# ViT tower with routed experts: setup loads reordered, clearing stores released from the setup's end, last scatters dealt out differently, slot table joined inside the expert stage

**Profile.** How to read it: one execution, slowest core, us unless ns; L and a number is a source line. 1 busy time by engine, 2 the same in 40 slices (tenths; PEclk the granted TensorE clock), 3 DMA queues, 4 the chain that set the end, 5 groups by cost and what they waited for, 6 DMA issues and landing times. The chain is left out here.

```text
span 4901.1 us, 101268 instructions
## 1 busy us (share of the span) xinstructions
PE 4476.3 (91%) x33408; PEld 3411.3 (70%) x33408; DVE 3386.5 (69%) x6503; ACT 2951.4 (60%) x4762; POOL 3005.0 (61%) x2508
## 2 busy tenths in 40 slices
PE   4999999989999998998998999864999999999998
PEld 3666666656666666665666666534999999999997
DVE  3787788878787887887887788752555555555554
ACT  1788888878887887887887788861222222222221
POOL 1566667767766776776776676754555555555553
PEclk9999999999999999999999999976999999999999
DMA  3332323322323232332323232302233233232222
GB/s 94 63 77 56 78 64 69 74 59 54 79 56 73 57 79 54 71 62 54 79 57 75 54 76 56 74 17 78 45 63 62 44 62 62 45 62 44 46 46 33
DMA packets 185692, 300.84 MB, mean 61 GB/s; under 512 B 38180, under 2 KB 158246, under 8 KB 171942
## 3 DMA queue, kind: packets, MB, share of 16 engines
q1 hardware_dynamic: 127910, 228.02, 21.1%
q0 software_dynamic: 57344, 67.41, 8.8%
HBM read 170.80 MB, written 123.21 MB: 60 GB/s over the span
## 5 line engine op out<-in xcount | busy, mean ns | idle before, releaser
L1638 ACT ACTIVATE h_f<-h_ps 128x512 f32<-128x512 f32 x512 | 305.4, 599 | 998.7 <-PE h_ps L1606 981.1
L1290 POOL TENSOR_TENSOR zb<-z_sb,b 128x512 f32<-128x512 f32 x512 | 545.9, 1066 | 540.2 <-DVE z_sb L1037 528.1
L1012 DVE TENSOR_REDUCE rmax<-b_ps 128x2 f32<-128x512 f32 x1024 | 700.5, 684 | 253.9 <-PE b_ps L613 247.8
L1540 POOL DMA_INDIRECT out<-eo,out_id x256 | 430.8, 1683 | 514.0 <-DMA out<-eo,out_id 324.0
L1294 POOL TENSOR_TENSOR u_sb<-zb,z_sb 128x512 f32<-128x512 f32 x512 | 651.5, 1272 | 117.6 <-POOL zb L1290 96.6
L1037 DVE TENSOR_SCALAR z_sb<-raw_ps 128x1024 int32<-128x1024 int32 x512 | 621.7, 1214 | 29.8 <-PE raw_ps L639 29.8
L861 ACT ACTIVATE p_sb<-sh_ps 128x1024 f32<-128x1024 f32 x512 | 521.3, 1018 | 160.6 <-PE sh_ps L639 151.4
L1618 PE MATMUL o_ps<-w_hi,ht_hi 128*128 128x256 f32 x2048 | 581.4, 284 | 0.0
L1618 PE MATMUL o_ps<-w_lo,ht_hi 128*128 128x256 f32 x2048 | 576.7, 282 | 0.0
L1618 PE MATMUL o_ps<-w_hi,ht_lo 128*128 128x256 f32 x2048 | 576.0, 281 | 0.0
L881 ACT ACTIVATE g_sb<-u_sb 128x1024 f32<-128x1024 f32 x512 | 541.2, 1057 | 16.2
(11 more groups left out here) (172 smaller groups left out, 10250.0 us busy)
## 6 DMA issues: line engine op xcount, KB each, us to landing
qk_dram<-qkp SPq DMA_DIRECT2D x384, 128.0 KB
q_stack<-qk_dram SPq DMA_DIRECT2D x384, 128.0 KB
k_stack<-qk_dram SPq DMA_DIRECT2D x64, 384.0 KB
xb<-in_x SPq DMA_DIRECT2D x64, 256.0 KB, 3.6
k_stack<-qk_dram SPq DMA_DIRECT2D x64, 256.0 KB
x_dram<-x SPq DMA_DIRECT2D x64, 256.0 KB, 2.6
out<-h SPq DMA_DIRECT2D x64, 256.0 KB, 4.1
w_raw<-in_w_experts SPq DMA_DIRECT2D x8, 2048.0 KB, 8.4
```

Source lines behind the costliest of these rows:

```text
L1012: dve.tensor_reduce(rmax[:, slot(h), :], b_ps[:, :].rearrange("p (l m) -> p l m", l=2), AX, ALU.max)\
L1290: pool.tensor_tensor(zb[:, :], z_sb[b][:, 1, :], b8[:, h:h + 1].broadcast_to((P, 512)), ALU.add)\
L1540: pool.indirect_dma_start(out=out, out_offset=bass.IndirectOffsetOnAxis(ap=out_id[q.b][:, j:j + 1], axis=0), in_=eo[q.b][:, j, :], in_offs ...
```

**Old kernel.**

| what | us |
|---|---|
| median of three runs | 4896.12 |
| the profiled execution itself | 4902.86 |
| its span | 4901.1 |
| PE / DVE / ACT / POOL busy in the span | 4476.3 / 3386.5 / 2951.4 / 3005.0 |
| setup: 23 loads issued by SyncE, about 0.5 each | 0.82 to 12.35 |
| setup: `k_stack`, `q_stack` pad fills on DVE, two each | 3.47 and 1.76 |
| clearing stores issued | 18.57 to 29.00 |
| first matmul of the tower | 37.16 |
| POOL, from one indirect store to the next at the tower's end | 1.27 |
| last indirect store of the tower | 3330.31 to 3331.28 |
| expert 0: high parts on ACT, 8 pieces | 3365.12 to 3369.38 |
| expert 0: low parts on POOL, 8 pieces | 3367.43 to 3377.24 |
| first matmul of the experts | 3377.62 |

**Task.**

```python
# x: 64 batches of 256 tokens, 256 wide
h = tok(x)                                    # windowed exp-weighted mixer, then a layer norm
h = h + attention(layernorm(h))               # 16 heads of 16; softmax and Cauchy weights, averaged
# routed feed-forward on the 16384 tokens t = layernorm(h)
logits = t @ wg                               # 8 experts
idx1, idx2 = the two largest of each token;   g1, g2 = their gates over their sum
loc1 = tokens earlier in line for idx1
loc2 = tokens earlier in line for idx2 + count of all first choices of that expert
f1 = idx1 * C + loc1;  f2 = idx2 * C + loc2   # dropped where loc >= C; C = 4096
disp[f1], disp[f2] = t
eo = gelu(disp @ w_gate[e]) @ w_down[e]
out = h + g1 * eo[f1] + g2 * eo[f2]
```

**Patch.** It has four parts. (1) In the setup ten loads go first, then the first two inputs, then the other constants, which get a semaphore of their own; VectorE waits for the ten only. The fills of the two stacks' pad rows move from VectorE to GpSimd, one after another. (2) The setup no longer waits for the clearing stores, nor are they held back until the loads have landed; their landing is waited for in the tower, before the first write over their source tiles. (3) The last eight steps scatter 3, 3, 1, 2, 2, 2, 1, 1 batches in place of 2, 2, 2, 2, 2, 2, 2, 1. (4) The stage that joins the tables is gone; its instructions stand at the head of the expert stage. There ScalarE issues the load of expert 0's weights, SyncE that of expert 1's behind the table, and GpSimd splits expert 0's low parts before the first gathers.

```diff
+EARLY = 10
@@ scattered_in
-    first = nb - 15 + 2 * (i.c - (nb - 4))
-    return [Batch(n) for n in range(first, min(first + 2, nb))]
+    first, count = {nb - 4: (nb - 15, 3), nb - 3: (nb - 12, 3), nb - 2: (nb - 9, 1), nb - 1: (nb - 8, 2), nb: (nb - 6, 2),
+                    nb + 1: (nb - 4, 2), nb + 2: (nb - 2, 1), nb + 3: (nb - 1, 1)}[i.c]
+    return [Batch(n) for n in range(first, first + count)]
@@ tower_program
             tower(nc, g)
-            finish_routes(nc, g)
         experts(nc, g)
@@ tower, setup, sync (the list `loads` has out_w, beta and t moved into its first ten)
-                for dst, src in loads:
+                for dst, src in loads[:EARLY]:
                     sp.dma_start(dst, src, allow_slow_non_contiguous=True).then_inc(s_w, 16)
-                sp.wait_ge(s_w, 16 * len(loads))
+                for b in range(2):
+                    sp.dma_start(xb[b][0:64, :], x[b:b + 1].rearrange("a c m -> (a c) m")).then_inc(x_in[b], 16)
+                for dst, src in loads[EARLY:]:
+                    sp.dma_start(dst, src, allow_slow_non_contiguous=True).then_inc(s_wb, 16)
                 sp.wait_ge(s_z, 1)
...
-                sp.wait_ge(s_zd, 32 + 32 * (PAD * dm // (P * 1024)))
+                sp.wait_ge(s_wb, 16 * (len(loads) - EARLY))
@@ tower, setup, gpsimd
+                pool.wait_ge(s_c1, 2)
+                for b in range(2):
+                    pool.memset(k_stack[b][96:128, :, :], 1.0).then_inc(s_k, 1)
+                    pool.wait_ge(s_k, 2 * b + 1)
+                    pool.memset(q_stack[b][96:128, :, :], 0.0).then_inc(s_k, 1)
+                    pool.wait_ge(s_k, 2 * b + 2)
@@ tower, setup, vector
-                    fills += [(xb[b][64:65, :], 1.0), (k_stack[b][96:128, :, :], 1.0), (q_stack[b][96:128, :, :], 0.0)]
+                    fills += [(xb[b][64:65, :], 1.0)]
...
-                dve.wait_ge(s_w, 16 * (12 + 5 + len(rows)))
+                dve.wait_ge(s_w, 16 * EARLY)
@@ tower, sync
-                load_x(Batch(0))
-                load_x(Batch(1))
                 turns(sp, nb, step, ahead=4)
@@ tower, scalar: qk_bias; gpsimd: remainder has the same with pool
+                    if n.reg is None and n.c == 0:
+                        act.wait_ge(s_zd, 32 + 32 * (PAD * dm // (P * 1024)))
@@ experts, sync
-                load_weights(0, 0)
+                sp.wait_ge(r_counts, 1)
+                for e in range(ne):
+                    n = sp.value_load(n1i[0:1, e:e + 1], min_val=0, max_val=cap)
+                    base = e * 2 * cap
+                    sp.dma_start(slot_dram[0][bass.ds(n + base, cap), :].rearrange("(a m) o -> a (m o)", a=16),
+                                 slot_dram[1][base:base + cap, :].rearrange("(a m) o -> a (m o)", a=16)).then_inc(r_joined, 16)
+                sp.wait_ge(r_joined, 16 * ne)
+                for e in range(ne):
+                    base = e * 2 * cap
+                    sp.dma_start(slots[:, e, :, :].rearrange("p j o -> p (j o)"),
+                                 slot_dram[0][base:base + cap, :].rearrange("(p j) o -> p (j o)", p=P)).then_inc(r_table, 16)
                 load_weights(1, 1)
@@ experts, gpsimd
+                for piece in range(pieces):
+                    pool.wait_ge(w_hi_ready, piece + 1)
+                    split_low(0, bass.ds(piece, 1))
+                pool.wait_ge(r_table, 16 * ne)
                 for ahead in range(2):
                     locate_rows(First(), ahead + 1)
                     for j in range(4):
                         gather_row(First(), ahead + 1, j)
-                for piece in range(pieces):
-                    pool.wait_ge(w_hi_ready, piece + 1)
-                    split_low(0, bass.ds(piece, 1))
@@ experts, scalar
+                act.dma_start(w_raw[0][:, :, :], w_experts[0:1].rearrange("a p k n -> (a p) k n")).then_inc(w_in[0], 16)
                 act.wait_ge(w_in[0], 16)
@@ experts, vector
+                dve.tensor_scalar(n1f[:, :], filled[:, 0, :], float(cap), None, ALU.min).then_inc(r_least, 1)
+                dve.wait_ge(r_least, 1)
+                dve.tensor_copy(n1i[:, :], n1f[:, :]).then_inc(r_counts, 1)
+                dve.wait_ge(r_table, 16 * ne)
```

More of the change, by code:

```diff
@@ L193, in tower_program @@
         g.update(passed=passed, scat_out=scat_out, rows_in=rows_in, out_added=out_added, ident=ident, slots=slots)
[L194 to L201, removed]
-            finish_routes(nc, g)
+        filled = keep("filled", [P, 2, ne])
+        g.update(filled=filled)
+        tower(nc, g)
         experts(nc, g)
@@ L332, in tower @@
         b_bf = b_ps[:, :].bitcast(BF16)
+        x_in = [sem(f"x_in{b}") for b in range(2)]
         s_w = sem("s_w")
+        s_wb = sem("s_wb")
         s_c0 = sem("s_c0")
@@ L341, in tower @@
         s_i = sem("s_i")
+        s_k = sem("s_k")
         with nc.Block() as block:
@@ L350, in _ @@
                     (mask_sb[:, :, :], g["mask_t"].rearrange("(s p) t -> p s t", p=P)),
+                    (outw_sb[:, :, :], out_w.rearrange("(k p) n -> p k n", p=P)),
+                    (beta_sb[:, :], g["beta"].partition_broadcast(P)),
+                    (t_sb[:, :], g["t_par"].partition_broadcast(P)),
                     (wg_sb[:, :, :], wg.rearrange("(k p) e -> p k e", p=P)),
@@ L353, in _ @@
                     (bqk[:, 2:4], g["bk"].rearrange("(m p) -> p m", p=P)),
-                    (beta_sb[:, :], g["beta"].partition_broadcast(P)),
-                    (t_sb[:, :], g["t_par"].partition_broadcast(P)),
                 ]
                 loads += [(w[:, :, :], d.rearrange("(k p) n -> p k n", p=P)) for w, d in
-                          ((outw_sb, out_w), (wqa, g["wq_t"]), (wka, g["wk_t"]), (wva, g["wv_t"]), (woa, g["wo_t"]))]
+                          ((wqa, g["wq_t"]), (wka, g["wk_t"]), (wva, g["wv_t"]), (woa, g["wo_t"]))]
                 loads += [(r[:, :], g[k].partition_broadcast(P)) for k, r in rows.items()]
-                for dst, src in loads:
+                for dst, src in loads[:EARLY]:
                     sp.dma_start(dst, src, allow_slow_non_contiguous=True).then_inc(s_w, 16)
-                sp.wait_ge(s_w, 16 * len(loads))
+                for b in range(2):
+                    sp.dma_start(xb[b][0:64, :], x[b:b + 1].rearrange("a c m -> (a c) m")).then_inc(x_in[b], 16)
+                for dst, src in loads[EARLY:]:
+                    sp.dma_start(dst, src, allow_slow_non_contiguous=True).then_inc(s_wb, 16)
                 sp.wait_ge(s_z, 1)
@@ L433, in tower @@
         passed = g["passed"]
-        x_in = [sem(f"x_in{b}") for b in range(2)]
         qk_out = [sem(f"qk_out{b}") for b in range(2)]
@@ L1275, in remainder @@
                 def remainder(n):
+                    if n.reg is None and n.c == 0:
+                        pool.wait_ge(s_zd, 32 + 32 * (PAD * dm // (P * 1024)))
                     need_alone(pool, passed["pool"], s["part_h"], n.before(1, 1))
@@ L1343, in _ @@
                     pool.wait_ge(scat_out[b], 64 * (nb // 2))
[L1346 to L1381, removed]
 def experts(nc, g):
@@ L1394, in experts @@
     out = g["out"]
+    filled, slot_dram = g["filled"], g["slot_dram"]
     gpe = cap // (4 * P)
@@ L1423, in experts @@
         o_ps = bank("o_ps", [P, 4, 256])
+        n1f = sb("n1f", [P, ne])
+        n1i = sb("n1i", [P, ne], I32)
+        r_least = sem("r_least")
+        r_counts = sem("r_counts")
+        r_joined = sem("r_joined")
+        r_table = sem("r_table")
         w_in = [sem(f"w_in{b}") for b in range(2)]
```

**Forecast.** TensorE was taken to stand still at three seams, with steady tower and expert loop unchanged. Savings of 11 + 8 + 8.6, some 28 us from 4896.12, gave 4868 us, range 4852 to 4885.

**Effect.** Change in run time: -0.3%.

The changed kernel takes 4879.68 us (median of 7 runs, 4872.54 to 4883.69); the kernel before, on the same chip, 4893.06 (7 runs, 4884.31 to 4902.54). The ratio is 0.997 with a 95% interval of 0.9958 to 0.9982: 9 to 21 us less by the interval, 13.4 by the medians. The forecast was 28 less than the 4896.12 of the first three runs before, 4868 us. The time lies inside the range that was given (4852 to 4885 us); it is a gain clear of the noise, but under half a per cent, and not the gain of over half a per cent that was called likelier.

What follows compares the result with a forecast made beforehand.

Steps and rivals of the forecast that it cites:

- the start: Setup: input lands during it, setup ends near 25 and TensorE starts near 26 instead of 37.16; 11 us less, 7 to 13.
- the tower's end: Last tower steps: 5 us less from fewer final indirect stores, plus 3 us from the steps before; 8 us in all.
- before the experts: Expert stage's start: weight load and splits pass under the table join, gathers come sooner, TensorE starts near 3369; 8.6 us less.
- seem paced by the DMA engines: Setup: the DMA engines seemingly set the pace of issuing the ten clearing stores, which took 10.4 us before.
- a gain of 3: Steps nb-4 to nb-2: 5 us more GpSimd stores in each of two, four fewer in nb-2, VectorE's 8.00 us wait gone; net 3 us.
- its way to no gain: Strongest rival: GpSimd limits nb-4 and nb-3, setup ends near 33, gathers wait behind the weight load; 4900 us.
- twelve scatters in a row cost 10 us there: Rival's claim for steps nb-4 and nb-3: GpSimd is their limit, so the twelve scatters in a row cost 10 us.
- now beside one: Experts' start: the first gathers' rows, late (3370.83) beside two weight loads, would run beside only one.
- the third part of that rival: Setup: stores paced by the DMA engines hold its end near 33, where the forecast had near 25.
- gathers follow at once: Experts' start: GpSimd's gathers begin as soon as the joined table is there, after load and both splits passed under the join.

**Why the prediction was right in direction and twice too large.**

The changed kernel is 13.4 us faster (4879.7 against 4893.1), where 28 were forecast as 11 at the start, 8 at the tower's end and 8.6 before the experts. That the time still fell inside the range is in part luck: in the traces the start gave more than its term, the tower's end nothing and the experts' start half, so errors of opposite sign met in the sum.

**Main cause.** What the change wins, it wins in the setup: with the new setup alone the kernel took 4872.4 us against 4883.75, 11.4 of the gain, while the new scatter schedule alone (three batches' stores in one step) took 4888.5, 4.7 slower, and joining the tables inside the expert stage alone 4884.0, no change that the runs can tell. The gain fell short mainly because the schedule gives nothing: with the old schedule put back the whole keeps its ratio of 0.997. The rest is missing before the experts, 4.3 us in the traces in place of 8.6.

**The start (forecast 11, range 7 to 13): right cause, term too small in the traces.** The step that was off is that the ten clearing stores "seem paced by the DMA engines", by which their issue was to take 10.4 us again; it took 7.2 (13.74 to 20.98), so the first matmul came at 21.5 and not near 26. The engines were no less busy (a share of 1.02 from 20 to 25 us, 1.01 in the kernel before), so what sets the pace of issue is open; the stores now finish beside the first matmuls. At a mark early in the tower, GpSimd's sum h of batch 0, the traces with the new setup are 16.4 us ahead in the mean. Of that 15.2 are the earlier first matmul (21.7 against 36.9 in the mean); the other 1.2 is less than single traces differ from there on (163.6 to 169.1 us). GpSimd's fills of the pad rows took 14.1 us and not the 10.5 that VectorE's durations gave, and ended before SyncE anyway.

**The tower's end (forecast 8): missed.** The last steps are numbered from nb, the number of batches: the change puts twelve indirect stores into each of the steps nb-4 and nb-3, where there were eight, and four into nb-2. The prediction took five microseconds for the shorter end, and "a gain of 3" for the steps with twelve stores, the step with four and a VectorE wait that goes. The end did get 5.0 us shorter, and the wait of 8.00 us did go. But the five steps before it grew by 5.6 us (232.7 against 227.1 in the mean), so the traces leave a loss of 0.6. The step that failed is this "gain of 3". The prediction had counted 5 us of stores for each of the two steps and then let the rest outweigh them; the two steps grew by 10.1 us, and the step with four stores gave 4.2 back. GpSimd is idle for over a third of the span (busy 61% before), but not where the stores stand: they stand ahead of the next pair's polynomial, which ScalarE, VectorE and TensorE all come to need. In step nb-3 GpSimd was away from polynomials for 20 us, 15.3 of it stores at 1.27 us and 5.2 a wait for the stores of two batches earlier, which two batches a step never ran into in those steps. With the third batch's stores moved behind three further polynomials, count and step unchanged, the five steps took 225.0 us and the kernel 4871.0 against 4891.5, ratio 0.9949. So the place of the stores, with the wait that it brings, made 8 of the 10.1 us in the trace, and not their number alone; the ratio's interval, 0.9932 to 0.9965, overlaps that of the whole change (0.9958 to 0.9982). In step nb-4, where that wait was at most 0.75 us, moving the stores won back only 1.9 of 6.4 us; what keeps the rest there was not isolated, nor was the block parted from the wait in step nb-3. What the vanished VectorE wait is worth by itself was not isolated either; with the batch moved, the step that had held it took 50.5 us against 52.9 with the old schedule. The prediction had named this outcome as its way to no gain ("twelve scatters in a row cost 10 us there"), and gathers that wait behind weight loads as well; both came, and only the third part of that rival, a setup that ends near 33, did not.

**Before the experts (forecast 8.6): half.** The load of expert 0's weights and their split into high and low parts did pass under the join of the tables, and TensorE no longer waited for low parts (4.82 us before). From the last indirect store to the first expert matmul the stretch went from 45.9 to 41.6 us in the mean. The step that failed is "now beside one" weight load, by which the first gathers were to come sooner. Expert 2's load waits only for expert 0's low parts to be done, and the change puts these ahead of the gathers; so it was issued at 3331.8, with expert 1's from 3328.68, and 4 MB ran beside the gathers just as before. The DMA engines were at a busy share of 1.04 there. With both loads held back until the first eight gathers had landed the stretch was 36.6 us, and the first transposes began 2.77 us after the start of the fourth gather in place of 7.34: the forecast's 8.6 and a little more were there to be had in the trace. A smaller part of the miss is that "gathers follow at once" was late too: GpSimd went straight from the last low part to the first gather's row numbers, at 3331.7, and the last table load had been issued at 3328.2; these loads took 1.9 us to land in the median, so by estimate the table was there a microsecond or more before the first gather began. The Trainium skill, page "DMA: Bandwidth & Descriptors", section "Issuing engines are not separate DMA queues", says that transfers begun by ScalarE, SyncE or GpSimd all end up on the same 16 engines and interleave. By that rule putting a load on another issuing engine frees nothing for the gathers, only its moment counts. The traces agree on the moment (7.34 us against 2.77 with nothing else changed); no run here moved a load to another issuing engine and left its moment as it was.

**What stays open.** The stretches of the traces add up to 16.4 - 0.6 + 4.3 = 20 us, the medians of the whole change give 13.4, of which 11.4 are already those of the new setup alone. The interval, 9 to 21 us, just holds both. The parts timed alone add up to less, 11.4 - 4.7 - 0.3 = 6.4 us, with an interval 8 to 9 us wide on each; so the timed runs rank the parts, but don't size them to the microsecond. The middle of the tower (from the sum h of batch 0 to that of batch 58), the same code in every kernel here, took between 2849.3 and 2861.0 us in eight traces, so single traces can't settle it; whether the timed runs of the new setup have a slightly longer middle was not shown. The changed kernel was never timed beside one of its variants, so what the old schedule, the moved batch or the held loads gain over it rests on ratios to the kernel before.

**What to carry to other kernels.**

Idle share of an engine says how much work it can take, not where: before adding a block of work, look at what stands next in that engine's order and who waits for it, and split the block. When work is moved ahead, follow every semaphore that it raises; here it released a 2 MB load into the very microseconds that were meant to be cleared. And when a stretch of identical code differs by 12 us from trace to trace, judge a change of 5 us by its own stretch of the trace in several kernels, and say so when the timed runs can't confirm it.

**What the runs showed of the hardware that was not expected.**

GpSimd's memsets held VectorE up in the setup. Four copies of `xid` took 0.49 us in the kernel before and 3.75 us beside GpSimd's memset of `q_stack`, ending as that memset ended (6.91 + 3.54 = 10.45; the copies at 10.57); the next instruction, 0.16 us before, took 3.56 beside the next memset:

```profile
10.49 3.56 DVE L412 TENSOR_SCALAR rank_e<-iota_i 128x8 f32<-128x8 int32 x1
10.51 3.51 POOL L391 MEMSET k_stack<- 32x4096 bf16 x1
```

The Trainium skill, page "SBUF — State Buffer", section "Who interferes with whom", says that VectorE's copies and tensor_scalar operations can use a second port pair that is GpSimd's only one, and that the pair is held for the whole instruction of whoever issues first, while the other is blocked. The trace agrees: 0.49 us became 3.75. It cost nothing here, since VectorE's last setup instruction began at 14.66 and SyncE issued its last store at 20.98.

The fill of `q_stack` took 1.76 us on VectorE and 3.54 on GpSimd, where it also runs over 4096 elements of 16 bits in place of 2048 of 32.

Indirect stores of eight-byte pairs can land late: in one of the last steps (nb-3) of the changed kernel a batch's four stores were issued by 3167.5 and GpSimd's wait for them ended at 3177.8, 10.3 us later. That is not new with the change: in the kernel before, six waits of VectorE for such stores in the steady tower ended 3.5 to 8.2 us after the last such store before them was issued. The direct transfers of the same tables landed in 2.0 us in the median. What held the indirect ones was not isolated.
